# First expert layer: a step's down product lags its gate product by four steps instead of three

## The chip, the cores and the metric

The kernel runs on one core of a Trainium2 chip. The metric is the device time of one execution in microseconds (us); the number given for a kernel is the median of its runs.

## What is computed

The program runs eight layers over 2048 tokens of 128 features. The second of them, the first expert layer, is the one that the change touches. It is a mixture of 8 experts with 512 hidden features each, of which two are weighted for each token:

```python
logits = flat @ gate_w + gate_b
topv, topi = lax.top_k(logits, TOP_K)                       # TOP_K = 2
topw = jax.nn.softmax(topv.astype(jnp.float32), axis=-1).astype(x.dtype)
routing = jnp.zeros_like(logits).at[jnp.arange(T)[:, None], topi].set(topw)

def body(acc, params):
    W1e, b1e, W2e, b2e, we = params
    h = jax.nn.gelu(flat @ W1e + b1e, approximate=False)
    out = h @ W2e + b2e
    return (acc + out * we[:, None], None)
final, _ = lax.scan(body, jnp.zeros_like(flat), (w1, b1, w2, b2, routing.T))
```

The layer's input is `_layernorm(x)`, and its output is added to x. The other layers are an attention before it and, behind it, attentions, a product-key layer and two more expert layers.

## The kernel before, in words

**Tiling.** The tokens are cut into NB = 4 blocks of BLK = 512. For each block the kernel computes all eight experts for every token and weights them with zeros where a token isn't routed. The hidden features are cut into K = 32 pieces of 128 (four for each expert); such a piece of one block is a *step* c. All matrices are split into a rounded part (`high`) and the remainder (`rest`), and each product of 128 x 128 weights with 512 tokens is three matmuls (`product3`, L675 to L677).

**A step** goes through four engines:
- TensorE: the *gate product*, first weights times the normalised tokens (`l0f_x_high`, `l0f_x_rest`), into one of four PSUM banks (GATE + c % 4).
- ScalarE (L891): GELU with bias, in place in that bank.
- VectorE (L949): times the routing weight. The weights of the block's tokens for one expert stand in `RD`, spread over all partitions; SyncE reads them from DRAM (`l0f_kept`), once in four steps. The result goes to `RW`.
- ScalarE (L883): rounds it to `l0f_hid_high`.
- GpSimd (L996): subtracts, which gives `l0f_hid_rest`.
- TensorE: the *down product*, second weights times `l0f_hid_high` and `l0f_hid_rest`, added to one PSUM bank (ACC) in which the 32 steps of a block are summed up.

The hidden pieces (`RW`, high and rest) have four slots each, c % 4. Slot c is free when down product c-4 is done (`slot_user`); ScalarE and GpSimd wait for that, VectorE waits for GpSimd's subtraction c-4, and gate product c waits for VectorE's product c-4.

**The order.** Each engine's order is written out by hand. In `experts_tensor` TensorE issues at step c gate product c and then down product c - `lag`; for c < `lag` the down products are those of the block before. In ScalarE's order (`experts_scalar`) the rounding of step c-1 stands behind the GELU of step c. The first block is laid out in the program; blocks 1 to 3 are iterations of a hardware loop.

**Between blocks.** At c == `lag` ScalarE copies the finished sum out of ACC (`copy_sum`, L877), and TensorE waits for that copy before it opens the new sum with the product of the second bias (`bias2`, L1108). At c == `lag` + 1 TensorE turns the copied sum (`turn`, L818); at c == `lag` + 2 VectorE adds it to x (L922), and at `lag` + 3 it takes the statistics for the next layer's norm (L206).

**Start and end.** In the first block, the routing weights are turned by TensorE at c == 1 (`route_turn`, L1085), stored by ScalarE (L1093), written to DRAM and read back spread. The `lag` down products that are left after the last gate product are issued at the end (L866).

Of the kernel before, what the change touches and what calls it, by code (L numbers as in the profile page):

```python
# [21 lines left out]
ACT = mybir.ActivationFunctionType  # L22
# [23 lines left out]
class Tally:  # L46


    def __init__(self, eng, sem):
        self.eng, self.sem, self.n = eng, sem, 0  # L50
# [184 lines left out]
def norm_scalar(act, k, nm, first=None, high=None):  # L235

    act.wait_ge(nm.var_ready, 1)
    act.activation(k.mom[:, 6, :], k.mom[:, 4, :], ACT.Sqrt, bias=k.eps[:, 0:1],
                   scale=1.0 / D).then_inc(nm.std_ready, 1)
    if nm.turn:  # L240
        if first:
            first()
        for b in range(NB):
            act.wait_ge(nm.xt_turned, b + 1)
            act.activation(k.XT[:, bass.ts(b, BLK)], k.PS[:, b, :], ACT.Copy).then_inc(nm.xt_ready, 1)
            if high:
                high(act, b)
# [456 lines left out]
class Experts:  # L704
# [6 lines left out]

    GATE, UP, ACC, TURN = 0, 2, 6, 7

    def __init__(self, k, name, passes, func, nm, ring, later=None, parts=False):
        self.k, self.passes, self.func, self.parts = k, passes, func, parts
        self.nm, self.XH, self.XL, self.later = nm, nm.XH, nm.XL, later
        region, at = ring
        self.ring = [k.region[region][:, at + BLK * n:at + BLK * (n + 1)] for n in range(SLOTS)]
        self.gate_ready = k.sem(f"{name}_gate_ready")
        self.acted = k.sem(f"{name}_acted")  # L720
        self.up_ready = k.sem(f"{name}_up_ready")
        self.multiplied = k.sem(f"{name}_multiplied")
        self.spread_loaded = [k.sem(f"{name}_spread_loaded{n}") for n in range(SLOTS)]
        self.weighted = k.sem(f"{name}_weighted")
        self.rounded = k.sem(f"{name}_hid_rounded")
        self.hidden_ready = k.sem(f"{name}_hidden_ready")
        self.down_done = k.sem(f"{name}_down_done")
        self.acc_read = k.sem(f"{name}_acc_read")
        self.out_turned = k.sem(f"{name}_out_turned")
        self.out_added = k.sem(f"{name}_out_added")  # L730
        self.paced, self.paced_count = k.sem(f"{name}_paced"), k.sem(f"{name}_paced_count")
        self.K = len(passes[0])
        self.gates = 2 if passes[0][0].up is not None else 4
        self.M = [k.RW[:, bass.ts(1 + n, BLK)] for n in range(2)]
        self.OT = k.RW[:, bass.ts(3, BLK)]

        self.lag = 3
        self.even = self.K // 4 * 4
        self.HID, self.HIGH, self.REST = [], [], []
        high = k.rounded(f"{name}_hid_high", "RB", 0, 5 * BLK)  # L740
        rest = k.rounded(f"{name}_hid_rest", "RB", 5 * BLK, 5 * BLK)
        for c in range(self.K):
            slot = c % 4 if c < self.even else 4
            self.HID.append(k.RW[:, bass.ts(4 + slot if slot < 4 else 0, BLK)])
            self.HIGH.append(high[:, bass.ts(slot, BLK)])
            self.REST.append(rest[:, bass.ts(slot, BLK)])

        self.no, self.last, n = [], {}, -1
        for c, st in enumerate(passes[0]):
            n += st.spread is not None and st.fresh  # L750
            self.no.append(n)
            if st.spread is not None:
                self.last[n] = c
        self.KS = n + 1
# [210 lines left out]
def experts_sync(sp, e, r, between=None):  # L965

    k = e.k
    if e.parts:
        r.keep(sp, 0)
    else:  # L970
        for q in range(NB):
            sp.wait_ge(r.wt_ready, q + 1)
            sp.dma_start(r.kept[:, bass.ts(q, BLK)], r.WT[:, bass.ts(q, BLK)]).then_inc(r.kept_ready[q], 16)
    for at, (g, i, c, n) in enumerate(e.spread_steps()):
        if e.parts and g == 0 and i + 1 < NB and c == r.KEPT:
            r.keep(sp, i + 1)
        if g == 0 and n == 0:
            sp.wait_ge(r.kept_ready[i], 16)
        if at >= SLOTS:
            j, m = divmod(at - SLOTS, e.KS)  # L980
            sp.wait_ge(e.weighted, j * e.K + e.last[m] + 1)
        first, count = e.passes[g][c].spread
        rows = over(r.kept[first:first + count, bass.ts(i, BLK)], 0, P // count)
        sp.dma_start(e.ring[n % SLOTS], rows).then_inc(e.spread_loaded[n % SLOTS], 16)
        if between and n == 9:
            between(g * NB + i)


def experts_gpsimd(pool, e):

    def block(j, i, g, steps, before):
        for c, st in enumerate(steps):
            pool.wait_ge(e.rounded, j * e.K + c + 1)
            wait_user(pool, e.down_done, e.slot_user(j, c))
            hid, high, rest = (slots[c][0:st.rows, :] for slots in (e.HID, e.HIGH, e.REST))
            pool.tensor_tensor(rest, hid, high, ALU.subtract).then_inc(e.hidden_ready, 1)  # L996
            job = e.job(j, i, g, c + 1)
            if job:
                e.later.subtract(pool, *job)

    e.blocks(pool, block)
# [42 lines left out]
def route_top2(dve, k, r, own, bias, renormalise):  # L1044

    dve.wait_ge(r.logits_ready, 1)
    lg = r.logits.rearrange("p (r e) -> p r e", e=r.E)
    if bias is None:
        own.settle(dve.tensor_copy(r.L, lg))
    else:  # L1050
        own.settle(dve.tensor_tensor(r.L, lg, over(bias, 1, r.R), ALU.add))
    for j in range(r.R):
        own.mark(dve.max(r.top[:, j, :], r.L[:, j, :]))
    own.wait()
    dve.tensor_tensor(r.W, r.L, r.top[:, :, 0:1].broadcast_to([P, r.R, r.E]), ALU.subtract).then_inc(r.shifted, 1)
    for j in range(r.R):
        own.mark(dve.max_index(r.at[:, j, :], r.top[:, j, :], r.L[:, j, :]))
    own.wait()
    iota = over(k.iota[:, 0:r.E], 1, r.R)
    own.mark(dve.tensor_tensor(r.T1, iota, r.at[:, :, 0:1].broadcast_to([P, r.R, r.E]), ALU.is_equal))  # L1060
    own.settle(dve.tensor_tensor(r.T2, iota, r.at[:, :, 1:2].broadcast_to([P, r.R, r.E]), ALU.is_equal))
    own.settle(dve.tensor_tensor(r.T1, r.T1, r.T2, ALU.add))
    dve.wait_ge(r.exped, 1)
    if not renormalise:
        own.settle(dve.tensor_reduce(r.z, r.W, AX.X, ALU.add))
    own.settle(dve.tensor_tensor(r.W, r.W, r.T1, ALU.mult))
    if renormalise:
        own.settle(dve.tensor_reduce(r.z, r.W, AX.X, ALU.add))
    own.settle(dve.reciprocal(r.rz, r.z))
    if not renormalise:  # L1070
        own.settle(dve.tensor_scalar(r.rz, r.rz, 0.5, None, ALU.mult))
    dve.tensor_tensor(r.W, r.W, over(r.rz, 2, r.E), ALU.mult).then_inc(r.w_ready, 1)
# [25 lines left out]
def gelu_experts(k):  # L1098
    nm, r = SplitNorm(k, "l0f", k.X, "RB", 8320, counted=True), Route(k, "l0f", E0, 1)
    w1, w2 = k.l0f_weights  # L1100
    steps = [Step(w1.pair(c * P), None, w2.pair(c * P), bias=k.col("b1_0", c), spread=(c // K0, 1),
                  fresh=(c % K0 == 0))
             for c in range(E0 * K0)]
    ex = Experts(k, "l0f", [steps], ACT.Gelu, nm, ("RD", 0))
    vec = k.sem("l0f_vector")

    def bias2(pe, i):
        pe.matmul(k.PS[:, ex.ACC, :], k.b2_0, r.WT[:, bass.ts(i, BLK)], start=True, stop=False)  # L1108

    with k.nc.Block() as block:  # L1110

        @block.sync
        def _(sp):
            experts_sync(sp, ex, r)

        @block.gpsimd
        def _(pool):
            k.clear_last(pool)
            experts_gpsimd(pool, ex)

        @block.vector
        def _(dve):
            own = Tally(dve, vec)
            nm.vector(dve, own)
            route_top2(dve, k, r, own, k.row("gate_b"), renormalise=True)
            experts_vector(dve, ex)

        @block.scalar
        def _(act):
            norm_scalar(act, k, nm, high=nm.high)  # L1130
            route_exp(act, r)
            act.preload_act_table(ex.func)
            experts_scalar(act, ex, r)

        @block.tensor
        def _(pe):
            pe.wait_ge(k.l0f_loaded, 48)
            norm_tensor(pe, k, nm, behind=lambda b: route_logits(pe, k, r, nm, k.gw0, b))
            experts_tensor(pe, ex, r, extra=bias2)
# [1226 lines left out]
```

## Time and profile before

| | |
|---|---|
| median of 3 runs | 1509.46 us (1505.84 to 1513.0) |
| span of the profiled execution | 1502.4 us |
| instructions | 23067 |
| first expert layer in it, first gate matmul to last addition | about 67 to 280 us |
| TensorE busy | 1321.7 us (88%) |
| VectorE busy | 1076.1 us (72%) |
| ScalarE busy | 923.2 us (61%) |
| GpSimd busy | 879.1 us (59%) |

The profiled execution is told by its span, from the first to the last instruction; no further time of its own is given for it. PE is TensorE's matmuls, PEld its weight loads, DVE is VectorE, ACT is ScalarE, POOL is GpSimd, SP is SyncE. A matmul's duration in the profile reaches over the start of the next, since they are pipelined: the pace is the distance from start to start. PEclk is the granted TensorE clock as a share of 2.4 GHz.

### The profile page before, as it was taken

The numbers are of one execution on the slowest core, as the hardware profiler recorded it, in microseconds if no ns is written. First come the engines' busy times: TensorE is split into PE (matmuls) and PEld (weight loads), VectorE is DVE, ScalarE is ACT, GpSimd is POOL, SyncE is SP. The second block draws the span as 40 slices with busy tenths as digits, with TensorE's granted clock in tenths as the row PEclk, the third lists the DMA queues.
The fourth block names the chain that finished last, engine by engine and source line by source line (L and its number), as shares of the span: only waits on it lengthen the run. The fifth ranks groups of instructions, "written<-read, shape, count | busy, mean of one in ns | idle before, by whom it ended". The sixth has DMA issues, their size and how long they took to land. (4 is left out here: it accounts for less than half of the span.)

```text
span 1502.4 us, 23067 instructions
## 1 busy us (share of the span) xinstructions
PE 1321.7 (88%) x7572; PEld 998.8 (66%) x7572; DVE 1076.1 (72%) x2235; ACT 923.2 (61%) x1392; POOL 879.1 (59%) x619
## 2 busy tenths in 40 slices
PE   8789999797788887879869999998898469999998
PEld 7767777455456666746657787885466448787786
DVE  6534454497699999969767766666576768778765
ACT  4567787654688786657546665555665346555554
POOL 4168888400699999922137776663156147665665
PEclk9789999899799999899789999999999679999999
DMA  6021111000000000040034446444000135454443
GB/s 256 1 58 43 49 42 35 2 2 1 1 1 1 1 0 0 0 171 1 2 108 125 124 128 178 127 128 154 13 1 1 56 96 130 122 132 121 130 125 86
DMA packets 51574, 103.46 MB, mean 69 GB/s; under 512 B 6248, under 2 KB 10928, under 8 KB 49936
## 3 DMA queue, kind: packets, MB, share of 16 engines
q1 hardware_dynamic: 51472, 102.17, 23.2%
q8 instruction: 55, 0.90, 0.3%
q14 instruction: 47, 0.39, 0.1%
HBM read 99.99 MB, written 2.16 MB: 68 GB/s over the span
## 5 line engine op out<-in xcount | busy, mean ns | idle before, releaser
L1563 POOL TENSOR_TENSOR RA<-RW 128x1024 f32<-128x1024 f32 x128 | 246.7, 1965 | 85.9 <-ACT RW L1524 85.9
L891 ACT ACTIVATE PS<-PS 128x512 f32<-128x512 f32 (+1 forms) x260 | 151.1, 582 | 205.6 <-PE PS L677 204.8
L996 POOL TENSOR_TENSOR l3f_hid_rest<-RW,l3f_hid_high 128x512 fp32r<-128x512 f32 x132 | 170.3, 1291 | 133.1 <-ACT l3f_hid_high L883 131.4
L996 POOL TENSOR_TENSOR l2f_hid_rest<-RW,l2f_hid_high 128x512 fp32r<-128x512 f32 x128 | 165.3, 1291 | 130.0 <-ACT l2f_hid_high L883 128.7
L996 POOL TENSOR_TENSOR l0f_hid_rest<-RW,l0f_hid_high 128x512 fp32r<-128x512 f32 x128 | 165.2, 1291 | 65.4 <-ACT l0f_hid_high L883 56.3
L949 DVE TENSOR_TENSOR RW<-RW,PS 128x512 f32<-128x512 f32 (+1 forms) x260 | 178.5, 687 | 9.0
L1594 PE MATMUL PS<-identf,RA 128*128 128x128 f32 x1024 | 140.0, 288 | 36.8 <-DVE RA L1485 32.4
L1594 PEld LDWEIGHTS PS<-identf,RA 128*128 128x128 f32 x1024 | 118.1, 147 | 72.6 <-DVE RA L1485 69.4
L949 DVE TENSOR_TENSOR RW<-RD,PS 128x512 f32<-128x512 f32 x128 | 87.8, 687 | 109.0 <-ACT PS L891 100.1
L1485 DVE SCALAR_TENSOR_TENSOR RA<-RA,RW,PS 128x1024 f32<-128x1024 f32 x128 | 156.9, 1276 | 10.9 <-ACT PS L1530 10.4
L1530 ACT ACTIVATE PS<-RA 128x1024 f32<-128x1024 f32 x128 | 130.1, 1026 | 54.3 <-DVE RA L1485 51.8
L944 DVE TENSOR_TENSOR RW<-RD,PS 128x512 f32<-128x512 f32 x128 | 87.9, 687 | 75.9 <-PE PS L677 66.6
L944 DVE TENSOR_TENSOR RW<-RB,PS 128x512 f32<-128x512 f32 x128 | 88.0, 687 | 65.4 <-PE PS L677 53.9
L891 ACT ACTIVATE PS<-PS,cols 128x512 f32<-128x512 f32 x128 | 84.6, 662 | 37.8 <-PE PS L677 37.5
L675 PE MATMUL PS<-l3f_x_high,l3f_first_high 128*128 128x512 f32 x224 | 90.2, 403 | 13.3 <-DVE RW L949 13.3
L883 ACT ACTIVATE l3f_hid_high<-RW 128x512 fp32r<-128x512 f32 x132 | 82.5, 625 | 16.6 <-DVE RW L949 16.0
L883 ACT ACTIVATE l2f_hid_high<-RW 128x512 fp32r<-128x512 f32 x128 | 80.0, 625 | 15.5 <-DVE RW L949 15.4
L676 PE MATMUL PS<-l3f_x_rest,l3f_first_high 128*128 128x512 f32 x224 | 88.3, 394 | 0.0
L677 PE MATMUL PS<-l3f_x_high,l3f_first_rest 128*128 128x512 f32 x224 | 88.2, 394 | 0.0
L883 ACT ACTIVATE l0f_hid_high<-RW 128x512 fp32r<-128x512 f32 x128 | 79.8, 623 | 5.5 <-DVE RW L949 5.5
L274 PE MATMUL PS<-identf,XN 128*128 128x128 f32 x128 | 31.1, 398 | 40.3 <-DVE XN L231 40.3
L675 PE MATMUL PS<-l0f_hid_high,l0f_w_high 128*128 128x512 f32 x128 | 56.5, 442 | 6.4 <-POOL l0f_hid_rest L996 6.4
(367 smaller groups left out, 3302.8 us busy)
## 6 DMA issues: line engine op xcount, KB each, us to landing
RD<-l2f_kept SPq DMA_DIRECT2D x128, 256.0 KB, 3.6
RB<-l3f_kept SPq DMA_DIRECT2D x128, 256.0 KB, 3.8
RD<-l0f_kept SPq DMA_DIRECT2D x32, 256.0 KB, 3.1
RA<-in_w SPq DMA_DIRECT2D x2, 2048.0 KB, 10.2
RA<-in_wg SPq DMA_DIRECT2D x2, 1024.0 KB, 9.7
RA<-in_wu SPq DMA_DIRECT2D x2, 1024.0 KB, 11.7
RA<-in_wd SPq DMA_DIRECT2D x2, 1024.0 KB, 13.5
RC<-in_wg SPq DMA_DIRECT2D x1, 2048.0 KB, 8.2
```

The lines of the kernel that those rows point to most:

```text
L675: pe.matmul(out, wh, xh, start=start, stop=False)
L676: pe.matmul(out, wh, xl, start=False, stop=False)
L677: return pe.matmul(out, wl, xh, start=False, stop=stop)
L883: act.activation(e.HIGH[c][0:st.rows, :], e.HID[c][0:st.rows, :], ACT.Copy).then_inc(e.rounded, 1)
L891: act.activation(gate, gate, e.func, bias=st.bias).then_inc(e.acted, 1)
L944: dve.tensor_tensor(product, factor, up, ALU.mult).then_inc(e.multiplied, 1)
L949: dve.tensor_tensor(place(e.HID, c, st), factor, PS[rows, e.GATE + c % e.gates, :], ALU.mult).then_inc(e.weighted, 1)
L996: pool.tensor_tensor(rest, hid, high, ALU.subtract).then_inc(e.hidden_ready, 1)
L1485: dve.scalar_tensor_tensor(A[h], A[h], v8[:, h, 7:8], SG[h % 2], ALU.is_ge, ALU.mult).then_inc(g_ready, 1)
L1530: act.activation(SG[h % 2], A[h], ACT.Sigmoid).then_inc(sig_ready, 1)
L1563: pool.tensor_tensor(*pair_scores(r, h), ALU.add).then_inc(added, 1)
L1594: mm = pe.matmul(gt[:, bass.ts(c, P)], A[h][:, bass.ts(c, P)], k.identf[:], start=(h == 0 and c % 4 == 0), stop=(h == NH - 1), is_transpos ...
```

## The change

The lag becomes a parameter of `Experts`, three where nothing is said, and the first expert layer passes four.

```diff
-    def __init__(self, k, name, passes, func, nm, ring, later=None, parts=False):
+    def __init__(self, k, name, passes, func, nm, ring, later=None, parts=False, lag=3):
...
-        self.lag = 3
+        self.lag = lag
...
-    ex = Experts(k, "l0f", [steps], ACT.Gelu, nm, ("RD", 0))
+    ex = Experts(k, "l0f", [steps], ACT.Gelu, nm, ("RD", 0), lag=4)
```

On TensorE at the start of the layer, the kernel before: rows with `l0f_x_high` and `l0f_x_rest` are gate products (here of steps 2 and 3), those with `l0f_hid_high` and `l0f_hid_rest` down products, L1108 is the bias product.

```order
L677 MATMUL PS<-l0f_x_high,l0f_w_rest_78 128x512
L675 MATMUL PS<-l0f_x_high,l0f_w_high_77 128x512
L676 MATMUL PS<-l0f_x_rest,l0f_w_high_77 128x512
L677 MATMUL PS<-l0f_x_high,l0f_w_rest_78 128x512
L1108 MATMUL PS<-RB,RA 128x512
L675 MATMUL PS<-l0f_hid_high,l0f_w_high_79 128x512
L676 MATMUL PS<-l0f_hid_rest,l0f_w_high_79 128x512
L677 MATMUL PS<-l0f_hid_high,l0f_w_rest_80 128x512
```

In the changed kernel the gate product of step 4 stands ahead of the bias, as this piece of the difference shows:

```order
 L676 MATMUL PS<-l0f_x_rest,l0f_w_high_77 128x512
 L677 MATMUL PS<-l0f_x_high,l0f_w_rest_78 128x512
+L675 MATMUL PS<-l0f_x_high,l0f_w_high_77 128x512
+L676 MATMUL PS<-l0f_x_rest,l0f_w_high_77 128x512
+L677 MATMUL PS<-l0f_x_high,l0f_w_rest_78 128x512
 L1108 MATMUL PS<-RB,RA 128x512
 L675 MATMUL PS<-l0f_hid_high,l0f_w_high_79 128x512
```

From there on every down product stands directly behind the gate product of four steps later, and at the end of the layer four down products follow one another instead of three. In the loop of blocks 1 to 3 a register instruction stands in each step, from step `lag` on. Before (bias product and what follows it in a later block):

```order
L1108 ISA
L1108 MATMUL PS<-RB,RA 128x512
L810 REGISTER_ALU
L675 MATMUL PS<-l0f_hid_high,l0f_w_high_79 128x512
L676 MATMUL PS<-l0f_hid_rest,l0f_w_high_79 128x512
L677 MATMUL PS<-l0f_hid_high,l0f_w_rest_80 128x512
L675 MATMUL PS<-l0f_x_high,l0f_w_high_77 128x512
L676 MATMUL PS<-l0f_x_rest,l0f_w_high_77 128x512
L677 MATMUL PS<-l0f_x_high,l0f_w_rest_78 128x512
L810 REGISTER_ALU
```

and now:

```order
L1108 ISA
L1108 MATMUL PS<-RB,RA 128x512
L675 MATMUL PS<-l0f_hid_high,l0f_w_high_79 128x512
L676 MATMUL PS<-l0f_hid_rest,l0f_w_high_79 128x512
L677 MATMUL PS<-l0f_hid_high,l0f_w_rest_80 128x512
L803 REGISTER_ALU
L675 MATMUL PS<-l0f_x_high,l0f_w_high_77 128x512
L676 MATMUL PS<-l0f_x_rest,l0f_w_high_77 128x512
L677 MATMUL PS<-l0f_x_high,l0f_w_rest_78 128x512
L675 MATMUL PS<-l0f_hid_high,l0f_w_high_79 128x512
```

The register instruction has moved from ahead of the down product to ahead of the gate product; the number of instructions on TensorE is the same. On ScalarE the copy of the sum moves by one step:

```order
 L883 ACTIVATE l0f_hid_high<-RW 128x512
-L877 ACTIVATE RW<-PS 128x512
 L889 REGISTER_ALU
 L891 ACTIVATE PS<-PS,cols 128x512
 L803 REGISTER_ALU
 L883 ACTIVATE l0f_hid_high<-RW 128x512
+L877 ACTIVATE RW<-PS 128x512
 L889 REGISTER_ALU
```

VectorE's addition and statistics move by one step as well; GpSimd and SyncE have the same instructions in the same order.

## Rows read from the trace of the kernel before

**Rows 1.** Groups by line, 92 to 272 us: busy us, mean ns | idle before
```profile
L996 POOL TENSOR_TENSOR l0f_hid_rest<-RW,l0f_hid_high 128x512 fp32r<-128x512 f32 x121 | 156.3, 1292 | 26.2 <-ACT l0f_hid_high L883 19.1
L891 ACT ACTIVATE PS<-PS,cols 128x512 f32<-128x512 f32 x121 | 80.1, 662 | 34.1 <-PE PS L677 33.8
L883 ACT ACTIVATE l0f_hid_high<-RW 128x512 fp32r<-128x512 f32 x120 | 74.8, 623 | 0.0
```

**Rows 2.** Timeline at the layer's start, ScalarE and GpSimd: start us, us
```profile
82.75 0.63 ACT L883 ACTIVATE l0f_hid_high<-RW 128x512 fp32r<-128x512 f32 x1 [5.24 <-DVE RW L949]
...
83.86 0.62 ACT L883 ACTIVATE l0f_hid_high<-RW 128x512 fp32r<-128x512 f32 x1
83.46 2.51 POOL L996 TENSOR_TENSOR l0f_hid_rest<-RW,l0f_hid_high 128x512 fp32r<-128x512 f32 x2 [37.15 <-ACT l0f_hid_high L883]
84.68 2.51 POOL L996 TENSOR_TENSOR l0f_hid_rest<-RW,l0f_hid_high 128x512 fp32r<-128x512 f32 x2
```

**Rows 3.** TensorE's timeline, block 2 from step 5 to block 3
```profile
186.39 0.48 PE L675 MATMUL PS<-l0f_x_high,l0f_w_high 128*128 x1
...
230.24 0.40 PE L677 MATMUL PS<-l0f_x_high,l0f_w_rest 128*128 x1
231.13 1.11 PE L1108 MATMUL PS<-RB,RA 8*128 x2 [0.49 <-ACT RW L877]
232.18 0.50 PE L675 MATMUL PS<-l0f_hid_high,l0f_w_high 128*128 128x512 f32 x1
232.51 0.39 PE L676 MATMUL PS<-l0f_hid_rest,l0f_w_high 128*128 128x512 f32 x1
...
234.13 0.39 PE L677 MATMUL PS<-l0f_hid_high,l0f_w_rest 128*128 128x512 f32 x1
```

**Rows 4.** Waits, 92 to 272 us: total us, times, longest us
```profile
PEld PS L675 <- POOL l0f_hid_rest L996: 22.3, 88, 0.8
```

**Rows 5.** Timeline of one step, from its gate product to its down product
```profile
163.01 0.39 PE L677 MATMUL PS<-l0f_x_high,l0f_w_rest 128*128 x1
163.30 0.19 PEld L675 LDWEIGHTS PS<-l0f_hid_high,l0f_w_high 128*128 128x128 f32 x1 [0.33 <-POOL l0f_hid_rest L996]
163.44 0.66 ACT L891 ACTIVATE PS<-PS,cols 128x512 f32<-128x512 f32 x1 [0.18 <-PE PS L677]
165.00 0.66 ACT L891 ACTIVATE PS<-PS,cols 128x512 f32<-128x512 f32 x1 [0.36 <-PE PS L677]
165.59 0.62 ACT L883 ACTIVATE l0f_hid_high<-RW 128x512 fp32r<-128x512 f32 x1
166.29 4.08 POOL L996 TENSOR_TENSOR l0f_hid_rest<-RW,l0f_hid_high 128x512 fp32r<-128x512 f32 x3 [0.28 <-ACT l0f_hid_high L883]
167.63 0.50 PE L675 MATMUL PS<-l0f_hid_high,l0f_w_high 128*128 128x512 f32 x1
```

**Rows 6.** ScalarE's timeline at the third border
```profile
230.25 0.59 ACT L877 ACTIVATE RW<-PS 128x512 f32<-128x512 f32 x1
```

**Rows 7.** TensorE's timeline at the layer's start
```profile
78.33 1.12 PE L1108 MATMUL PS<-RB,RA 8*128 8x512 f32 x2
84.78 0.80 PE L675 MATMUL PS<-l0f_hid_high,l0f_w_high 128*128 128x512 f32 x1 [5.33 <-POOL l0f_hid_rest L996]
...
86.23 0.63 PE L675 MATMUL PS<-l0f_x_high,l0f_w_high 128*128 128x512 f32 x1
...
90.07 0.63 PE L675 MATMUL PS<-l0f_hid_high,l0f_w_high 128*128 128x512 f32 x1
```

**Rows 8.** Windows at the layer's start: granted clock behind the POOL column
```profile
82.00:84.00 2.00, 0.00 (x0) 0.00 (x0) 1.28 (x2) 1.25 (x3) 0.54 (x1) 0.50 0.96 135
...
90.00:92.00 2.00, 2.00 (x9) 1.57 (x8) 0.69 (x1) 1.27 (x3) 0.71 (x2) 0.83 0.00 0
```

**Rows 9.** TensorE's timeline at the layer's end
```profile
272.65 0.39 PE L677 MATMUL PS<-l0f_x_high,l0f_w_rest 128*128 x1
...
276.93 0.50 PE L675 MATMUL PS<-l0f_hid_high,l0f_w_high 128*128 128x512 f32 x1 [0.26 <-POOL l0f_hid_rest L996]
```

## The prediction

> **What bounds the kernel now.** I first read the page's busy times (the table above): TensorE is busy for 88% of the span, no other engine for more than 72%. That is an average over eight layers, and the change touches one of them, the first expert layer, which runs from about 67 to 279 us. So I read that layer alone.
>
> The groups by line for 92 to 272 us [rows 1] show what a step needs: TensorE six matmuls of 512 columns, ScalarE a GELU of 662 ns and a rounding of 623 ns, GpSimd a subtraction of 1292 ns. ScalarE and GpSimd need about 1.3 us of every step each. They can start one behind the other even faster: where work was queued, two roundings on ScalarE started 1.11 us apart and two subtractions 1.22 us apart [rows 2]. TensorE's matmuls start 0.231 us apart where nothing is late: 232.51 to 234.13 us is seven spacings, 1.62 us [rows 3]. Six of them are 1.39 us. TensorE is the layer's bound, if it never waits.
>
> It does wait. The waits of the same stretch [rows 4] name GpSimd's subtraction as the releaser of the weight load of a down product (L675) 88 times, 22.3 us in total. That is idle time of the weight loader, most of which lies under the matmul before it, so it is not the loss. The loss is read from the starts of the matmuls. From the first matmul of step 5 in block 2 (186.39 us) to the last of the gate product of step 3 in block 3 (230.24 us) lie 182 spacings [rows 3]: 43.85 us, against 182 x 0.2314 = 42.12. So 1.73 us are lost in a stretch with 30 down products, **0.058 us for each**.
>
> The timeline of one step shows why [rows 5]. The last matmul of a gate product c starts at 163.01; its GELU starts at 163.44. But the rounding of step c stands behind the GELU of step c+1 in ScalarE's order, and that GELU waits for gate product c+1 (it starts at 165.00, 0.36 us after ScalarE was free). So the rounding starts at 165.59, the subtraction at 166.29, the down product at 167.63: 4.62 us after 163.01. With a lag of three, TensorE comes to this down product after 3 x 1.39 + 0.23 = 4.40 us. It is 0.2 us early. Part of the delay is a whole step, so it moves with the step's own length: the rest is 4.62 - 1.44 = 3.18 us, from which lag three needs a step of at least (3.18 - 0.23) / 2 = 1.47 us, about what is seen here (1.44: three down products in the 4.33 us from 163.30 to 167.63).
>
> **The change, part by part.** TensorE's instructions are the same in number. A down product stands one gate product later, and so do the copy of the sum on ScalarE and what hangs on it.
>
> *Steady stretch.* With lag four TensorE comes to down product c after 4 x 1.39 + 0.23 = 5.79 us, against the 4.57 us (3.18 + 1.39) that it takes: 1.2 us to spare, so no down product waits. Of the 128, steps 0 to 2 run before the clock has risen, 124 to 127 belong to the tail, and the first two of each later block follow the bias product and don't wait (they lie outside the stretch counted above): 128 - 3 - 4 - 6 = 115. 115 x 0.058 = **6.6 us** saved. Bounds: half of it, 3.3, if other small waits stay; with a spacing of 0.230 us it would be 7.6.
>
> A rule bears on the price of a matmul. In rows 3 the spacing that nothing delays is 0.231 us. The Trainium skill (TensorE: Matmul & The Clock Gate, Back-to-back issue gap) gives columns / 2.4 GHz + 2.5 ns, which is 0.216 us for 512. By that the engine would run six in 1.29 us, and the saving would be an estimate of 17 us. The trace disagrees at the places where nothing waits, and the sum takes its 0.231.
>
> *New wait of the rounding.* The four slots of the hidden blocks stay four. So ScalarE's rounding of step c waits for down product c-4, which TensorE now issues right behind gate product c, not a step before. By rows 5 the last matmul of that down product starts 0.69 us behind gate product c's last, and ends 0.39 later, at +1.1 us; ScalarE comes to the rounding at 1.39 + 0.44 + 0.59 = +2.4 us. So 1.3 us are to spare. Cost nothing, covered by the GELU of step c+1. If that cover went, the rounding would be late, and behind it the GELU of c+2.
>
> *Register instructions.* Each step has one on TensorE's queue, which moves from ahead of the down product to ahead of the gate product. The seven spacings of rows 3 hold both places, and their mean is the 0.231. Cost nothing.
>
> *Block borders.* The bias product (L1108) opens the new sum and waits for ScalarE's copy of the old one (L877). At the third border the last gate matmul starts at 230.24, the bias product at 231.13, the first down matmul at 232.18 [rows 3]; the copy starts at 230.25 [rows 6]. All of it moves by one step, and the distances between the last old down product, the gate product behind it, the copy and the bias stay. Cost and gain nothing.
>
> *Start of the layer.* TensorE is done with gate product 3 and the bias at 79.4 us [rows 7], then waits. VectorE's first product waits for the weights that are read back from DRAM, and releases the first rounding at 82.75 [rows 2]; down product 0 starts at 84.78. In between the granted clock has fallen to 0.50, the 1.2 GHz level [rows 8]; there a matmul takes 0.427 us (86.23 to 90.07 is nine spacings [rows 7]). In the changed kernel gate product 4 needs only that first product of VectorE and runs from 82.8 to 84.1, then the bias, which took 1.05 us at full clock [rows 3], so 1.9 at half (an estimate), to 86.0; then down 0, gate 5, down 1 of 1.28 us each, done at 89.8. Before, the same work ends at 90.07. That is 0.25 us. TensorE starts again 2.0 us sooner (82.8 for 84.78); the clock rose about 6 us after that start (0.83 in 90 to 92 us [rows 8]). If it rises 2.0 us sooner too, that is 2.0 x (1 - 0.231 / 0.427) = 0.9 us more. I take both: **1.1 us**. Bounds 0 and 2.
>
> *Tail of the layer.* The last gate matmul starts at 272.65, the last down product at 276.93, 4.28 us later, and in between TensorE waits three times [rows 9]. The 4.28 us are the other engines' time and stay, but one down product (three matmuls, 0.69 us) moves from ahead of the last gate product to behind it, into those waits: **0.7 us**. Bounds 0 and 1.2.
>
> The sum is 6.6 + 1.1 + 0.7 = 8.4 us. Against the profiled execution (span 1502.4 us) that is 1494.0. The median of the three runs is 1509.46, which is 7.1 above that span, and I carry the distance over: **1501.1 us**. Two kernels can be told apart here from about 0.5%, 7.5 us, so the forecast lies just beyond that line.
>
> **The rivals.**
> 1. *Half of the small waits stay.* They come from the order on TensorE's queue and not from GpSimd alone. For it: in rows 5 only every third down product waits visibly (0.33 us before the weight load at 163.30, the next is that of 167.63), and 0.058 us on average is little. Against: right behind a border, in the same loop and over the same kinds of instructions, the spacing is 0.231 [rows 3]. Saved 3.3 + 1.8 = 5.1: 1504.4 us.
> 2. *Nothing of it is seen.* ScalarE or GpSimd is the true pace, and the wait only moves to the gate products (on the weighted block). Against: 1.11 and 1.22 us per step where work is queued [rows 2], under the 1.39. Saved 0 to 2: 1508.5 us.
> 3. *TensorE goes faster than 0.231 us.* The waits, not the engine, set the spacing; with them gone the next pace is GpSimd's 1.22 us [rows 2]. 115 x (1.44 - 1.22) + 1.8 = 27 us saved, 1482 us. Against: seven spacings with nothing late. By the Trainium skill's rule above the step would end at 1.29 us instead.
> 4. *Slower: the slot becomes a ring.* Down product c-4, rounding c, subtraction c, down product c now form a ring of four steps, 5.56 us. By rows 5 it needs 0.85 (start of down to end of its last matmul) + 0.05 + 0.70 + 1.34 = 2.94 us. If the signal of the down product reached ScalarE over 2.6 us late, the ring would set the pace; at 3.1 us the step is 6.04 / 4 = 1.51 us, and 115 x (1.51 - 1.44) - 1.8 = 6 us are lost, at 3.3 us late 12. The price at 3.1 gives 1515.5 us. Against: such signals take about 0.05 us in rows 5 (matmul 163.01 + 0.39, GELU 163.44).
>
> That the change does not do what it says is excluded by the order of the built kernel, shown above.
>
> **How the numbers follow.** Forecast (all small waits go, 7 to 9.5 us saved) 0.57; rival 1 0.26; rival 2 0.09; rival 3 0.02; rival 4 0.03; the remaining 0.03 is a start that gains more (the clock rises in time with gate product 4, 2 us), 1499 us. Leaving out rivals 3 and 4 and the far half of rival 2, the range is 1497.5 to 1507.5; it has some 2 us of scatter of a median on either side, since the three runs lie up to 3.6 us from theirs. Of the forecast's case about four fifths lie beyond 7.5 us saved (0.45); with rival 3 and the better start, faster by over 0.5% is 0.50, within 0.5% 0.47, slower 0.03.
>
> **What would show it.** In the changed profile the wait of L675's weight load for GpSimd falls from 22.3 us to a few; 182 spacings that correspond to rows 3 take 42.1 to 42.5 us; bias waits of about 0.9 us at three borders stay; the first matmul after the idle time starts near 82.8 us and is a gate product; the distance from the last gate matmul to the last down product stays at about 4.3 us; the layer's last down product (276.93 us now [rows 9]) starts near 268.5. I am wrong if the spacings stay at 0.241 us, if L883 shows waits for L677, or if the border waits grow.

## The result, and the profile after

The changed kernel takes 1496.72 us (median of 18 runs, 1493.7 to 1505.93), the kernel before 1507.68 us in 18 runs on the same chips. The ratio is 0.9932, with a 95% interval of 0.992 to 0.9945: 10.3 us faster (8.3 to 12.1). The prediction had the direction and the mechanism, but too small a gain (8.4 us), and its range began at 1497.5. Of the 4.4 us between its 1501.1 and the measured 1496.72, 1.8 us are the starting point: it subtracted from 1509.46, the median of three runs, where 18 runs give 1507.68.

The waits of the steady stretch (92 to 266 us) of the changed kernel, to set beside [rows 4]; columns are total us, times, longest:

```profile
ACT PS L891 <- PE PS L677: 26.0, 119, 1.9
POOL l0f_hid_rest L996 <- ACT l0f_hid_high L883: 9.5, 13, 1.9
...
PEld PS L675 <- POOL l0f_hid_rest L996: 2.3, 3, 0.8
POOL l0f_hid_rest L996 <- PE PS L677: 2.2, 1, 2.2
PE PS L1108 <- ACT RW L877: 2.0, 3, 0.7
```

The weight load of a down product waited for GpSimd 88 times, 22.3 us; now 3 times, 2.3 us. These three stand right behind the bias product, one at each border, as here at the second:

```profile
181.45 0.19 PEld L675 LDWEIGHTS PS<-l0f_hid_high,l0f_w_high 128*128 128x128 f32 x1 [0.76 <-POOL l0f_hid_rest L996]
```

So none is left in the steady stretch. The rounding on ScalarE (L883), which has to wait for down product c-4, does not appear as a waiter for TensorE; GpSimd's subtraction waits for a down product once, at 91.8 us, before the start of the layer is over. What is left at the borders (L1108 for L877) is 2.0 us in three waits.

TensorE's timeline in block 2, the counterpart of [rows 3]: the first matmul behind the turn, the first matmul of each of the next down products, and then the border:

```profile
184.01 0.48 PE L675 MATMUL PS<-l0f_x_high,l0f_w_high 128*128 x1
...
184.80 0.40 PE L675 MATMUL PS<-l0f_hid_high,l0f_w_high 128*128 128x512 f32 x1
...
186.19 0.39 PE L675 MATMUL PS<-l0f_hid_high,l0f_w_high 128*128 128x512 f32 x1
...
187.55 0.39 PE L675 MATMUL PS<-l0f_hid_high,l0f_w_high 128*128 128x512 f32 x1
...
188.91 0.39 PE L675 MATMUL PS<-l0f_hid_high,l0f_w_high 128*128 128x512 f32 x1
...
225.40 0.39 PE L677 MATMUL PS<-l0f_x_high,l0f_w_rest 128*128 x1
226.46 1.11 PE L1108 MATMUL PS<-RB,RA 8*128 x2 [0.67 <-ACT RW L877]
227.51 0.50 PE L675 MATMUL PS<-l0f_hid_high,l0f_w_high 128*128 128x512 f32 x1
```

182 spacings take 225.40 - 184.01 = 41.39 us, against 43.85 before and 42.1 forecast. The distances between down products show the pace: 1.39 us from 184.80, right behind the interruption by the turn, then 1.36, 1.36 and so on to the next border. A step of 1.39 us is what I had taken for TensorE's pace. Here it is that of the first step after an interruption; the settled one is 1.36 (0.2267 us a matmul). The border has kept its form: 1.05 us from the last gate matmul to the bias product, then 1.05 to the down product.

The layer from the turning of the routing weights to the last turn of a sum is 195.91 us (74.64 to 270.55) against 205.15 (73.43 to 278.58) before: 9.2 us less. The span of this one execution is only 5.0 us shorter than that of the profile before (1497.4 to 1502.4). 1.2 us of the difference lie ahead of the layer, and 2.3 in the attention behind it. The windows over the end of that attention show what differs there, first of before, then of after; the granted clock is the third value from the end:

```profile
360.00:375.40 15.40, 9.35 (x112) 8.12 (x109) 6.19 (x21) 3.21 (x4) 0.00 (x0) 0.84 0.00 1
```

```profile
352.00:369.66 17.66, 11.59 (x112) 10.27 (x110) 6.22 (x21) 3.21 (x4) 0.00 (x0) 0.69 0.00 1
```

The same 112 matmuls are granted 0.84 in one execution and 0.69 in the other, at a place that the change does not touch. From the last turn of the layer to the first turn of the layer behind the attention (L274) it is 99.8 us here (270.55 to 370.35) and 97.5 before (278.58 to 376.11); in a second profile of the changed kernel (e9) it is 97.6 (270.31 to 367.92). So these 2.3 us are scatter, and single profiles have to be compared by stretches and runs by medians.

### The profile page after: what moved, and what is told of

It is laid out like the page before. It is cut to its first block and busy times, and to the rows that moved or that the text cites. A ratio compares the mean times of both kernels' runs of the same rounds, so it can differ in the third digit from the quotient of the medians.

```text
span 1497.4 us, 23067 instructions
## 1 busy us (share of the span) xinstructions
PE 1318.9 (88%) x7572; PEld 1009.8 (67%) x7572; DVE 1076.2 (72%) x2235; ACT 923.1 (62%) x1392; POOL 879.5 (59%) x619
## 5 line engine op out<-in xcount | busy, mean ns | idle before, releaser
L1485 DVE SCALAR_TENSOR_TENSOR RA<-RA,RW,PS 128x1024 f32<-128x1024 f32 x128 | 157.0, 1277 | 11.3 <-ACT PS L1530 10.7
L675 PE MATMUL PS<-l3f_x_high,l3f_first_high 128*128 128x512 f32 x224 | 90.7, 405 | 12.8 <-DVE RW L949 12.8
L883 ACT ACTIVATE l3f_hid_high<-RW 128x512 fp32r<-128x512 f32 x132 | 82.5, 625 | 16.1 <-DVE RW L949 15.4
L883 ACT ACTIVATE l2f_hid_high<-RW 128x512 fp32r<-128x512 f32 x128 | 80.0, 625 | 15.8 <-DVE RW L949 15.8
L677 PE MATMUL PS<-l3f_x_high,l3f_first_rest 128*128 128x512 f32 x224 | 88.8, 396 | 0.0
L883 ACT ACTIVATE l0f_hid_high<-RW 128x512 fp32r<-128x512 f32 x128 | 79.8, 623 | 5.4 <-DVE RW L949 5.4
L274 PE MATMUL PS<-identf,XN 128*128 128x128 f32 x128 | 30.9, 395 | 40.9 <-DVE XN L231 40.9
L675 PE MATMUL PS<-l2f_x_high,l2f_first_high 128*128 128x512 f32 x128 | 52.0, 407 | 10.3 <-DVE RW L949 10.3
## 6 DMA issues: line engine op xcount, KB each, us to landing
RA<-in_w SPq DMA_DIRECT2D x2, 2048.0 KB, 10.3
```

Of the source, the lines that this page charges most:

```text
L675: pe.matmul(out, wh, xh, start=start, stop=False)
L677: return pe.matmul(out, wl, xh, start=False, stop=stop)
L883: act.activation(e.HIGH[c][0:st.rows, :], e.HID[c][0:st.rows, :], ACT.Copy).then_inc(e.rounded, 1)
L1485: dve.scalar_tensor_tensor(A[h], A[h], v8[:, h, 7:8], SG[h % 2], ALU.is_ge, ALU.mult).then_inc(g_ready, 1)
```

## The experiments

The theories are these. **A**: the chain from a gate product to its down product was late at lag three, and that alone set the step. **D**: the order on TensorE's queue, or the place of the register instruction, sets it. **B**: with the larger lag the wait for the slot becomes the bound. **C**: the gain comes from the start. Three more come up on the way. **F**: the order of gate and down products pays by itself, in the other expert layers too. **G**: a longer pause of TensorE at a block border brings its clock down. **H**: lag five brings it down in some other way. In the timelines of the experiments line numbers behind an edit are shifted by a few.

### e3: lag three with a shorter chain

```diff
+            if e.gates == 4 and (c >= 4 or known(j, 1)):
+                rest, hid, high = (a[:, 0:BLK // 2] for a in (rest, hid, high))
             pool.tensor_tensor(rest, hid, high, ALU.subtract).then_inc(e.hidden_ready, 1)
```

> Lag three, TensorE's order as in the kernel before; from step 4 on GpSimd subtracts only half of the 512 columns, the other half of the remainder is stale, so this leaves work out. It takes about 0.6 us from the chain between gate and down product. Theory A: 3.18 - 0.6 + 1.36 = 3.94 us is less than the 4.31 us in which TensorE comes to the down product, so the waits vanish at lag three as well and 182 spacings take 41.3 us as at lag four; the time is that of lag four but for the ends (ratio about 0.994). Theory D (the order on TensorE's queue or the place of the register instruction sets the pace): the spacings stay at 43.9 us.

Ratio 0.9923 (0.9891 to 0.9955). TensorE's timeline of block 2:

```profile
183.21 0.48 PE L675 MATMUL PS<-l0f_x_high,l0f_w_high 128*128 x1
...
224.58 0.39 PE L677 MATMUL PS<-l0f_x_high,l0f_w_rest 128*128 x1
```

41.37 us, as with lag four, though TensorE's order is that of the kernel before. No wait of L675 for GpSimd is left. The edit (`e.gates == 4` holds in this layer alone) leaves out half of each subtraction from step 4 on, which then takes 0.74 us instead of 1.3, so it shortens the chain and halves GpSimd's work at once; but with lag four GpSimd does all of its work and the step is the same 1.36 us, so it is not GpSimd's load. The chain was the cause, and A is shown from this side; D is excluded.

### e4: lag four with a longer chain

```diff
-            if c >= 1:
-                round_hidden(j, c - 1, steps[c - 1])
+            late = 2 if e.gates == 4 else 1
+            if c >= late:
+                round_hidden(j, c - late, steps[c - late])
             elif known(j, 1):
-                round_hidden(j - 1, K - 1, before[K - 1])
+                round_hidden(j - 1, K - late + c, before[K - late + c])
```

> Lag four, but ScalarE rounds step c-2 behind GELU c instead of step c-1, which adds one step to the chain. Theory A: the chain is then 3.18 + 2 steps and TensorE comes to the down product after 4 steps + 0.23, so the step must be at least (3.18 - 0.23) / 2 = 1.475 us by my reckoning, exactly as in the kernel before: 182 spacings take 43.9 us again, and the gain of the change is gone but for the start (ratio 0.998 to 1.001). Theory D: TensorE's order is that of lag four, so the spacings stay at 41.3 us and the ratio at 0.993.

Ratio 1.0005 (0.998 to 1.003). TensorE's timeline of block 2:

```profile
187.89 0.48 PE L675 MATMUL PS<-l0f_x_high,l0f_w_high 128*128 x1
...
231.85 0.39 PE L677 MATMUL PS<-l0f_x_high,l0f_w_rest 128*128 x1
```

and the waits of 92 to 270 us:

```profile
PEld PS L675 <- POOL l0f_hid_rest L998: 19.8, 71, 0.8
```

43.96 us, and the weight load waits for GpSimd again. One step more of lag and one step more of chain cancel. From both sides, then: the step is about (chain - 0.23) / steps of lag, which for the kernel before is (4.62 - 0.23) / 3 = 1.46 us for a measured 1.45 (6 x 43.85 / 182), until TensorE's own 1.36 us take over.

### e2: only the start

```diff
+            ahead = first and e.gates == 4
+            for d in ([] if ahead and c == 4 else [3, 4] if ahead and c == 3 else [c]):
+                wait_user(pe, e.weighted, e.gate_user(j, d))
...
+                product3(pe, PS[0:st.rows, e.GATE + d % e.gates, :], steps[d].gate, x, True,
+                         True).then_inc(e.gate_ready, 1)
```

(in the kernel before)

> Lag three, but in the first block gate product 4 stands ahead of the bias product. Theory A: the steady stretch stays as in the kernel before (182 spacings in about 43.9 us), and only the start changes: TensorE starts 2 us sooner after its idle time, which is worth 0.25 us of work, and up to 0.9 us more if the granted clock rises sooner as well. Ratio 0.999 to 1.000. Theory C (most of the gain comes from the start and the clock): ratio 0.995 or lower with the spacings unchanged.

Ratio 0.9997 (0.9976 to 1.0018). 182 spacings take 43.94 us (185.37 to 229.31), and the layer 204.43 us instead of 205.15. Here is the start on TensorE's timeline; in this execution the clock had not yet fallen when gate product 4 ran (0.23 us from 82.63 to 82.86), and fell during the bias:

```profile
82.29 0.50 PE L675 MATMUL PS<-l0f_x_high,l0f_w_high 128*128 128x512 f32 x1 [4.18 <-DVE RW L951]
82.63 0.40 PE L676 MATMUL PS<-l0f_x_rest,l0f_w_high 128*128 128x512 f32 x1
82.86 0.40 PE L677 MATMUL PS<-l0f_x_high,l0f_w_rest 128*128 128x512 f32 x1
83.19 2.03 PE L1110 MATMUL PS<-RB,RA 8*128 8x512 f32 x2
85.15 0.80 PE L675 MATMUL PS<-l0f_hid_high,l0f_w_high 128*128 128x512 f32 x1
85.74 0.63 PE L676 MATMUL PS<-l0f_hid_rest,l0f_w_high 128*128 128x512 f32 x1
```

C is out: the start gives less than a microsecond, and this measurement can't tell it from nothing.

### e1 and e10: lag five

```diff
-    ex = Experts(k, "l0f", [steps], ACT.Gelu, nm, ("RD", 0), lag=4)
+    ex = Experts(k, "l0f", [steps], ACT.Gelu, nm, ("RD", 0), lag=5)
```

> Theory A (the chain from a gate product to its down product was late at lag three, and nothing else in the layer was): at lag four no down product of the steady stretch waits any more, so lag five leaves the step at 1.36 us. Only the ends gain: one down product more (0.68 us) falls into the waits behind the last gate product, and one gate product more runs before the first down product. 1 to 2 us less than lag four, ratio to the kernel before about 0.992. Theory B (the slot ring: rounding c now waits for down product c-4, which TensorE issues behind gate product c+1): ScalarE shows waits of L883 for L677, and if these are long the step grows beyond 1.36 us and the time comes out above that of lag four.

Ratio 0.9986 (0.9963 to 1.0008): nearly all of the gain is gone, and neither theory had said so in this form. The steady step is 1.36 us (182 spacings in 41.36 us). B's wait is there (L883 waits for L677 nine times, 9.4 us), but only about the borders. Here is the second border on TensorE, and the windows over it:

```profile
179.72 0.39 PE L677 MATMUL PS<-l0f_x_high,l0f_w_rest 128*128 x1
180.93 1.12 PE L1108 MATMUL PS<-RB,RA 8*128 x2 [0.82 <-ACT RW L877]
...
185.72 0.60 PE L818 MATMUL PS<-identf,RW 128*128 128x128 f32 x4
```

```profile
178.00:180.00 2.00, 2.00 (x10) 1.41 (x8) 1.21 (x2) 1.86 (x4) 1.94 (x2) 1.00 0.05 17
180.00:182.00 2.00, 1.18 (x4) 0.32 (x3) 0.85 (x2) 1.19 (x3) 1.45 (x2) 1.00 0.35 114
182.00:185.00 3.00, 3.00 (x9) 2.31 (x9) 0.00 (x0) 0.88 (x2) 0.76 (x1) 0.54 0.00 0
185.00:187.00 2.00, 2.00 (x11) 1.65 (x10) 0.69 (x1) 1.05 (x2) 0.82 (x2) 0.84 0.00 0
```

Behind the border the granted clock falls to half for 3.3 us. It does so at all three borders: from the bias product to the turn it takes 4.8 us each time, 3.2 with lag four. Ahead of it, TensorE came to the bias product 1.21 us after the last gate matmul (179.72 to 180.93; this distance is what I call the pause); with lag four it was 1.05 us, and the clock held. But the first border of the kernel before has a pause of nearly the same length, 1.18 us, and there the clock stayed at 1.00 (third value from the end of the window) and bias to turn took 3.22 us:

```profile
133.29 0.40 PE L677 MATMUL PS<-l0f_x_high,l0f_w_rest 128*128 x1
134.47 1.12 PE L1108 MATMUL PS<-RB,RA 8*128 x2 [0.79 <-ACT RW L877]
```

```profile
135.00:137.00 2.00, 2.00 (x9) 1.24 (x7) 0.30 (x1) 0.13 (x1) 1.28 (x1) 1.00 0.23 74
```

So these traces give no length of pause at which the clock falls.

> Lag five with one sum, again. If the fall of the clock at the three borders belongs to it and not to one execution, it shows again (4.8 us from bias product to turn instead of 3.2, three times), and the ratio is 0.996 to 0.998; if it was one execution's luck, the ratio is 0.992 to 0.993.

Ratio 0.9992 (0.9974 to 1.001), bias to turn 4.52, 4.50 and 4.46 us. The fall belongs to lag five. It is not the whole loss: the layer is 3.8 us longer than with lag four in the first profile (199.71 for 195.91) and 5.4 in the second (200.76 for 195.39 in e9), while the ratios are 8 to 9 us apart. Where the rest is lost is open.

### e11: lag four with a longer pause at the border

```diff
-            if c == e.lag and known(j, 1):
+            if c == e.lag and known(j, 1) and e.gates != 4:
                 copy_sum(j)
...
             act.activation(gate, gate, e.func, bias=st.bias).then_inc(e.acted, 1)
+            if c == e.lag and known(j, 1) and e.gates == 4:
+                copy_sum(j)
```

> Lag four, but ScalarE copies the finished sum one GELU later, so the bias product comes about 1.8 us after the last gate matmul instead of 1.05. Theory G (a longer pause at the border brings TensorE's clock down): the granted clock falls behind each border, as with lag five; bias to turn takes 4.8 us or so, and with the longer pause itself some 7 us are lost: ratio 0.998. Theory H (only lag five's order does it): the clock holds, 3 x 0.75 = 2.2 us are lost: ratio 0.9945.

Ratio 1.0 (0.9983 to 1.0017). The pause is 1.89 us (184.09 to 185.98), and the clock falls, here in the windows over the second border:

```profile
184.00:186.00 2.00, 0.50 (x4) 0.08 (x2) 1.23 (x2) 1.85 (x4) 1.73 (x2) 1.00 0.15 24
186.00:188.00 2.00, 2.00 (x4) 1.01 (x5) 0.00 (x0) 0.21 (x1) 1.26 (x1) 0.71 0.44 108
188.00:190.00 2.00, 2.00 (x6) 1.52 (x6) 0.00 (x0) 0.00 (x0) 0.00 (x0) 0.50 0.00 0
190.00:192.00 2.00, 2.00 (x12) 1.64 (x11) 0.69 (x1) 1.21 (x2) 0.59 (x1) 0.94 0.00 0
```

At two of the three borders in this execution bias to turn took 4.7 and 4.8 us. At the third it took 3.2, behind the same pause, and the clock held:

```profile
232.51 0.39 PE L677 MATMUL PS<-l0f_x_high,l0f_w_rest 128*128 x1
234.40 1.12 PE L1110 MATMUL PS<-RB,RA 8*128 x2 [1.50 <-ACT RW L877]
...
237.63 0.60 PE L818 MATMUL PS<-identf,RW 128*128 128x128 f32 x4
```

The steady step stays 1.36 us (182 spacings in 41.39). So the clock falls at lag four too when the pause is longer, but not each time; what decides between the borders is not shown.

### e6, e7, e8 and e12: blocks laid out, and two sums

In e6 the blocks of this layer are laid out in the program instead of the loop:

```diff
-        if self.parts:
+        if self.parts or self.gates == 4:
```

> Lag four, and the layer's blocks 1 to 3 laid out in the program instead of a hardware loop, so every wait is on a constant and the register instruction of each step is gone. Theory A: the step stays at 1.36 us (182 spacings 41.4 us), since neither register instructions nor the loop set it; the borders may lose the 0.3 us of register work. Theory D: the step becomes shorter than 1.36 us.

Ratio 0.9961 (0.9945 to 0.9977); the step is 1.36 us (182 spacings in 41.36), which excludes the register instructions once more. The layer is 1.5 us shorter than with the change alone (194.37 us), and yet the ratio is not lower. e7 is e6 with the sums of even and odd blocks in two banks, and the wait for the copy ahead of the turn instead of the bias:

```diff
+    def acc(self, j):
+        return self.ACC - j % 2 if self.gates == 4 else self.ACC
...
-                if c == e.lag and known(j, 1):
+                if c == e.lag and known(j, 1) and e.gates != 4:
                     pe.wait_ge(e.acc_read, j)
...
             if c == e.lag + 1 and known(j, 1):
+                if e.gates == 4:
+                    pe.wait_ge(e.acc_read, j)
                 turn()
```

> As the unrolled kernel, and the sums of even and odd blocks stand in two PSUM banks, so the bias product no longer waits for ScalarE's copy of the old sum. Each of three borders loses its wait of about 0.7 us: 2 us less than the change alone, ratio about 0.9918. The steady step stays at 1.36 us.

Ratio 0.9953 (0.9935 to 0.9971). The layer takes 192.42 us, 3.5 less than with the change alone, and yet the kernel is not faster than it. e12 repeats it:

> Two sums, unrolled, lag four, again. In its first profile the layer was 3.5 us shorter than with the change alone, but the ratio was not lower. If that was scatter, the ratio here is 2 us below that of the changed kernel of this batch (0.9915 to 0.992); if laying the blocks out costs elsewhere what it saves here, it is at or above 0.993 again.

0.9933 (0.9911 to 0.9956), beside 0.9933 of the changed kernel in the same batch, with a layer of 193.11 us against 195.39. e8 is e7 with lag five:

> The same with lag five. With one sum, lag five showed the granted clock at 0.50 for some 3 us behind each of three borders, where TensorE had stood for 1.2 us between the last gate matmul and the bias product; at lag four it stood for 1.05 and the clock held. Theory G (that pause brought the clock down): without the pause the clock stays at 1.00 at the borders and lag five is as fast as lag four or 0.5 us faster, ratio about 0.991. Theory H (lag five brings it down in some other way, such as the rounding that waits for TensorE behind a border): the clock falls again and from the border to the turn it takes 4.8 us instead of 3.2.

Ratio 0.9941 (0.9925 to 0.9958), against 0.9986 and 0.9992 with one sum. TensorE's timeline and the windows at the second border:

```profile
181.06 0.39 PE L677 MATMUL PS<-l0f_x_high,l0f_w_rest 128*128 128x512 f32 x1
181.38 1.12 PE L1114 MATMUL PS<-RB,RA 8*128 8x512 f32 x2
182.43 0.50 PE L675 MATMUL PS<-l0f_hid_high,l0f_w_high 128*128 128x512 f32 x1
...
184.61 0.60 PE L822 MATMUL PS<-identf,RW 128*128 128x128 f32 x4
```

```profile
182.00:184.00 2.00, 2.00 (x9) 1.30 (x8) 0.69 (x1) 1.05 (x2) 0.85 (x1) 1.00 0.17 58
184.00:186.00 2.00, 2.00 (x13) 1.65 (x12) 0.69 (x1) 1.47 (x4) 1.71 (x2) 1.00 0.00 0
```

The pause is 0.32 us, the clock stays at 1.00, bias to turn takes 3.23 us: lag five alone doesn't bring the clock down, so H is out, as far as e8 differs from lag five by its pause; its blocks are laid out too, and lag five was not run laid out with one sum. With e11, where lag four with a longer pause loses the clock, this speaks for G. The rounding waits for TensorE here as well (six times, 6.0 us between 92 and 266 us), and the layer is as short as with lag four (192.80 us for 192.42), so B's wait is not what costs. Where the 2 to 3 us go that two sums save within the layer is not settled: from the last turn of the sum to the end the two-sum kernels at lag four took 1229.0 and 1228.9 us, the changed kernel 1226.9 and 1223.9, and single executions scatter by as much.

### e5 and e9: all three expert layers at lag four, and the change once more

```diff
-    ex = Experts(k, "l2f", passes, ACT.Silu, nm, ("RD", 0), later, parts=True)
+    ex = Experts(k, "l2f", passes, ACT.Silu, nm, ("RD", 0), later, parts=True, lag=4)
...
-    ex = Experts(k, "l3f", [steps], ACT.Silu, nm, ("RB", 9856), later, parts=True)
+    ex = Experts(k, "l3f", [steps], ACT.Silu, nm, ("RB", 9856), later, parts=True, lag=4)
```

> Lag four in all three expert layers. In the profile of the changed kernel the weight load of L675 waits for the remainder (GpSimd) 0 times in the second expert layer and 3.1 us in total in the third, where GpSimd or the gate products set the pace. Theory A (a larger lag pays only where a down product waits for the chain): no further gain but about 0.5 us in each tail; ratio to the kernel before as for the change alone, 0.992 to 0.994. Theory F (the order of gate and down products itself pays): 10 us more in each of the two other layers, ratio about 0.98.

Ratio 0.9933 (0.9917 to 0.9949), the same as the change alone. Between the first and the last subtraction the second expert layer takes 266.8 us instead of 268.5 (the changed kernel), the third 278.1 instead of 278.6. F is out.

> The changed kernel itself, beside the others of this batch on one chip. Ratio 0.993 as before; 182 spacings in 41.4 us, no fall of the granted clock at the borders, 3.2 us from bias product to turn.

Ratio 0.9933 (0.9907 to 0.9959). No version beat the changed kernel beyond the intervals. (e3, at 0.9923, leaves work out.)

## Why the prediction was right in its mechanism and wrong in its size

- *What bounds the layer*: right. e3 and e4 show it from both sides: shorten the chain at lag three and the waits go, lengthen it by a step at lag four and they come back to 43.96 us.
- *Steady stretch, 6.6 us*: **this is the term that was mis-sized.** It measured 115 x (43.85 - 41.39) / 30 = 9.4 us. I took TensorE's own pace from seven spacings "where nothing is late" [rows 3], 0.2314 us. They were the first ones behind an interruption, and after the change the first step behind the turn still takes 1.39 us before it settles to 1.36. In the kernel before, TensorE was held up by a late down product about every third step and seldom settled, but its trace does show the faster pace, in the second step behind the turn of block 2:

```profile
187.87 0.39 PE L675 MATMUL PS<-l0f_x_high,l0f_w_high 128*128 x1
...
189.23 0.39 PE L675 MATMUL PS<-l0f_x_high,l0f_w_high 128*128 x1
```

  These are six spacings in 1.36 us, and the same is found at four more places between 97 and 272 us. Most steps of that trace that no late down product touches take 1.38 to 1.42 us, also the second ones behind a late one; what slows those is not shown. The bound that I gave upwards, 0.230 us, came from the same rows and was too narrow too.
- *The skill's rule on the spacing*: the Trainium skill (TensorE: Matmul & The Clock Gate, Back-to-back issue gap) gives 0.216 us, as the gap of an isolated matmul; for a stream of weight loads and matmuls it gives 0.131. The settled 0.2267 lies between 0.216 and my 0.231 and above both of the section's values, so the trace disagrees with them here; that the pace lies below 0.231 was right.
- *New wait of the rounding*: right, none at lag four. It appears at lag five, about the borders.
- *Register instructions*: right, nothing (e3, e6).
- *Block borders*: right in sum. The pauses ahead of the bias were 1.18, 0.97 and 0.89 us and are 1.05, 1.05 and 1.06 now, 0.1 us more over the three; I had read the third border alone. What I had not considered is that a longer pause can cost clock, as with lag five.
- *Start, 1.1 us*: too large. TensorE did restart 2.0 us sooner after the turning of the weights (83.99 - 74.64 = 9.35 us for 84.78 - 73.43 = 11.35), with a gate product, as forecast. But the clock did not rise sooner: a matmul took 0.23 us again 18.1 us after that turning, for 17.4 before. By gate product 8 the start had lost 0.4 us in this pair of profiles: its first matmul comes 20.16 us after that turning (94.80) for 20.40 (93.83), with one down product of 0.7 us fewer ahead of it. In e2, where the start is alone, the layer is 0.7 us shorter. The 0.9 us for an earlier rise was the part that failed.
- *Tail, 0.7 us*: right. The last gate matmul (264.62) and the last down product (268.90) are 4.28 us apart as before, with one down product more between them.

The sum by what was measured is 9.4 + 0.7 (tail) - 0.1 (borders) - 0.4 to + 0.7 (start) = 9.6 to 10.7 us, against 10.3 by the ratio and 9.2 to 9.8 by the layer's length in two profiles. Rival 1 (half of the waits stay) and rival 2 are refuted by the steady stretch without a wait, rival 4 by the rounding that never waits at lag four. Rival 3 was half right: TensorE does go faster than 0.231 us, but the next pace is its own, 0.2267 us or 1.36 a step, and not GpSimd's 1.22. The range failed at its lower end for two reasons together. With the steady term at 9.4 us the forecast would have been 1498.3 us, still inside the range; the median of three runs that it started from was 1.8 us above that of 18, which is scatter.

## What to carry to other kernels

Where an engine is interrupted every few steps, the spacings right behind a restart are not its own pace: look for the shortest undisturbed step anywhere in the trace, and let the range reach to it. A step can't be shorter than (chain - what lies between the products) / steps of lag, and lag and chain can be traded step for step; beyond the point where the wait is gone, more lag gives only its tail. Before lengthening anything in front of TensorE, measure its pauses at borders: with lag five they were 0.16 us longer, and the clock that fell behind them cost 1.2 to 1.6 us at each of six borders.

## What the hardware showed that I had not expected

- TensorE's matmuls of 512 columns, each with its own weights, start 0.232 us apart in the first step behind the turn (1.39 us) and 0.2267 us apart from the second on (1.36), with the changed kernel in every step up to the next border.
- A pause of 1.21 us at the border, followed by a bias product that uses 8 rows and takes 1.05 us, brought the granted clock to 0.50 for some 3.3 us at six of six borders in two profiles with lag five; a pause of 1.89 us with lag four did at two of three; one of 1.18 us in the kernel before did not, nor did 1.05 us, nor 0.32. The Trainium skill (TensorE: Matmul & The Clock Gate, A second HAM failure mode: psum-queue depth-cycling) tells of a kernel whose clock swings because TensorE pauses briefly between groups of matmuls; by that rule, the trace agrees where the clock fell, at eight of the nine borders with a pause of 1.2 us or more. One such fall costs 1.2 to 1.6 us here.
